# Mean and variance of two layer norms from the aggregate instruction

### What does this kernel compute?

```python
def _layernorm(x, axis=-1, eps=1e-05):
    m = jnp.mean(x, axis=axis, keepdims=True)
    v = jnp.var(x, axis=axis, keepdims=True)
    return (x - m) / jnp.sqrt(v + eps)

x = L0_attn_hidden                              # (1, 1024, 256)
x = _layernorm(x + _L0_attn_ref(x, ...), axis=-1)
x = _layernorm(x + _L0_ffn_ref(x, ...), axis=-1)
```

### What was edited?

In `moments`, difference, sum, square and scaling of the two half-row statistics go; a `bn_aggr` for each tile writes mean and variance side by side into one small tile, and one operation adds epsilon. The semaphore that counts the parts goes up by one a call instead of three, and the normalizations read the mean from the new tile.

```diff
--- before.py
+++ after.py
@@ -124,7 +124,7 @@
             return ctx.enter_context(nc.semaphore(name))
 
         def moment_tiles(name, n):
-            return {k: sb(f"{name}_{k}", [P, n]) for k in ("sum", "diff", "m2", "sq", "mean", "var", "m2n")}
+            return {"mean_var": sb(f"{name}_mean_var", [P, n, 2]), "var": sb(f"{name}_var", [P, n])}
 
         bank = [ctx.enter_context(nc.psum_tensor(f"bank{i}", [P, 512], F32)) for i in range(8)]
 
@@ -805,18 +805,13 @@
                             bank[STATE_BANK[j]][lo:hi, c * P + lo:c * P + hi], ALU.mult, ALU.add)
                 last.then_inc(S_ready, 1)
 
-            def moments(g, stat, m, n, eps, parts_done, var_ready):
-
-                nc.vector.tensor_tensor(m["diff"][:], stat[:, :, 1], stat[:, :, 4], ALU.subtract)
-                nc.vector.tensor_tensor(m["m2"][:], stat[:, :, 2], stat[:, :, 5], ALU.add)
-                nc.vector.tensor_tensor(m["sum"][:], stat[:, :, 1], stat[:, :, 4], ALU.add).then_inc(parts_done, 1)
-                dve.wait_ge(parts_done, 3 * g + 1)
-                nc.vector.scalar_tensor_tensor(m["sq"][:], m["diff"][:], 0.25, m["diff"][:], ALU.mult, ALU.mult)
-                nc.vector.tensor_scalar(m["m2n"][:], m["m2"][:], 1.0 / n, eps, ALU.mult,
-                                        ALU.add).then_inc(parts_done, 1)
-                dve.wait_ge(parts_done, 3 * g + 2)
-                nc.vector.tensor_tensor(m["var"][:], m["sq"][:], m["m2n"][:], ALU.add).then_inc(var_ready, 1)
-                nc.vector.tensor_scalar(m["mean"][:], m["sum"][:], 0.5, None, ALU.mult).then_inc(parts_done, 1)
+            def moments(g, stat, m, eps, parts_done, var_ready):
+
+                for j in range(J):
+                    last = nc.vector.bn_aggr(m["mean_var"][:, j], stat[:, j])
+                last.then_inc(parts_done, 1)
+                dve.wait_ge(parts_done, g + 1)
+                nc.vector.tensor_scalar(m["var"][:], m["mean_var"][:, :, 1], eps, None, ALU.add).then_inc(var_ready, 1)
 
             def centre_v():
 
@@ -866,15 +861,15 @@
                     last = nc.vector.bn_stats(stat1[:, j], a[:, j])
                 last.then_inc(stat1_done, 1)
                 dve.wait_ge(stat1_done, g + 1)
-                moments(g, stat1, m1, C, LN_EPS, mv1_done, var1_ready)
+                moments(g, stat1, m1, LN_EPS, mv1_done, var1_ready)
 
             def norm1(g, a):
                 dve.wait_ge(rs1_ready, g + 1)
-                dve.wait_ge(mv1_done, 3 * g + 3)
+                dve.wait_ge(mv1_done, g + 1)
                 dve.wait_ge(yT_psum, g + 1)
                 dve.wait_ge(res2_ready, g + 1)
                 for j in range(J):
-                    last = nc.vector.tensor_scalar(y[:, j], a[:, j], m1["mean"][:, j:j + 1], rs1[:, j:j + 1], ALU.subtract,
+                    last = nc.vector.tensor_scalar(y[:, j], a[:, j], m1["mean_var"][:, j, 0:1], rs1[:, j:j + 1], ALU.subtract,
                                                    ALU.mult)
                 last.then_inc(y_ready, 1)
 
@@ -938,14 +933,14 @@
                     last = nc.vector.bn_stats(stat2[:, j], a[:, j])
                 last.then_inc(stat2_done, 1)
                 dve.wait_ge(stat2_done, r)
-                moments(r - 1, stat2, m2, C, LN_EPS, mv2_done, var2_ready)
+                moments(r - 1, stat2, m2, LN_EPS, mv2_done, var2_ready)
 
             def norm2(r, a, j0=0, j1=J):
                 dve.wait_ge(rs2_ready, r + 1)
-                dve.wait_ge(mv2_done, 3 * r)
+                dve.wait_ge(mv2_done, r)
                 dve.wait_ge(stored, 16 * min(r, G))
                 for j in range(j0, j1):
-                    last = nc.vector.tensor_scalar(outs[:, j], a[:, j], m2["mean"][:, j:j + 1], rs2[:, j:j + 1],
+                    last = nc.vector.tensor_scalar(outs[:, j], a[:, j], m2["mean_var"][:, j, 0:1], rs2[:, j:j + 1],
                                                    ALU.subtract, ALU.mult)
                 last.then_inc(out_ready, 1)
 
```

### What does the profiler show before the change?

How to read it: one execution, slowest core, us unless ns; L and a number is a source line. 1 busy time by engine, 2 the same in 40 slices (tenths; PEclk the granted TensorE clock), 3 DMA queues, 4 the chain that set the end, 5 groups by cost and what they waited for, 6 DMA issues and landing times.

```text
span 239.2 us, 3977 instructions
## 1 busy us (share of the span) xinstructions
PE 218.2 (91%) x1432; PEld 184.1 (77%) x1432; DVE 155.5 (65%) x344; ACT 90.1 (38%) x195; POOL 107.8 (45%) x114
## 2 busy tenths in 40 slices
PE   7998897998984999999999999998899799999992
PEld 5667566585654799897778898996689799868991
DVE  2299999668663499545984996255659944346333
ACT  2136721932344822602368334214162353113510
POOL 3073455697475657513731466220135645012441
PEclk9999999999999999999999999999999999999999
DMA  6903900010001100000011000000300000000101
GB/s 163 379 5 105 381 21 1 0 47 0 1 1 44 47 0 3 0 4 0 0 44 47 0 0 4 0 1 3 74 13 0 3 0 3 0 1 3 44 0 44
DMA packets 4931, 8.89 MB, mean 37 GB/s; under 512 B 593, under 2 KB 3249, under 8 KB 4529
## 3 DMA queue, kind: packets, MB, share of 16 engines
q1 hardware_dynamic: 4496, 8.39, 10.3%
q10 hardware_dynamic: 416, 0.25, 0.4%
HBM read 7.60 MB, written 1.05 MB: 36 GB/s over the span
## 4 chain that ended last, share of the span: by engine, by line
PE 28%; DVE 24%; issue 23%; POOL 14%; ACT 5%; DMA 3%; POOLq 0%; DVEq 0%; ACTq 0%
PE bank L1319 8%; DVE A L788 7%; DVE wdec L780 5%; PE bank L1332 4%; ACT A L559 3%; DMA xT<-xT_dram 3%; DVE h L925 2%; POOL x_k L382 2%; DVE rq L775 2%; PE bank L1159 2%; PE bank L1305 2%; PE bank L1287 2%; DVE xxx L739 2%; POOL wg_lo L417 2%; POOL x_r L382 1%
## 5 line engine op out<-in xcount | busy, mean ns | idle before, releaser
L395 POOL TENSOR_TENSOR kq<-kq,wdec 128x256 f32<-128x256 f32 x28 | 25.6, 916 | 44.2 <-PE bank L1208 44.2
L423 POOL TENSOR_TENSOR h_lo<-h,h_hi 128x256 fp32r<-128x256 f32 x32 | 28.7, 901 | 14.5 <-ACT h_hi L625 14.5
L1208 PE MATMUL bank<-rq,kq 128*128 128x128 f32 x224 | 31.3, 282 | 3.6 <-DVE rq L775 2.5
L1208 PEld LDWEIGHTS bank<-rq,kq 128*128 128x128 f32 x224 | 27.5, 190 | 7.5 <-DVE rq L775 5.3
L610 ACT ACTIVATE sg<-bank,wsu 128x256 f32<-128x256 f32 x32 | 15.1, 472 | 31.9 <-PE bank L1319 31.9
L775 DVE TENSOR_TENSOR rq<-rq,wdec 128x512 f32<-128x512 f32 x28 | 23.9, 853 | 2.5 <-PE bank L1208 2.5
L925 DVE SCALAR_TENSOR_TENSOR h<-bank,wsu,sg 128x256 f32<-128x256 f32 x32 | 15.3, 478 | 12.9 <-ACT sg L610 12.9
L748 DVE SCALAR_TENSOR_TENSOR mixed<-bank,vec,xx 128x256 f32<-128x256 f32 x40 | 17.1, 475 | 6.7 <-PE bank L1123 6.2
L1319 PE MATMUL bank<-xh_hi,wu_lo 128*128 128x256 f32 x64 | 20.4, 319 | 1.1 <-DVE h L925 0.8
L780 DVE TENSOR_TENSOR wdec<-wdec 128x256 f32<-128x256 f32 (+6 forms) x28 | 17.6, 629 | 2.6 <-ACT A L559 2.6
L1332 PE MATMUL bank<-wd_hi,h_lo 128*128 128x256 f32 x64 | 19.2, 300 | 0.0
(11 more groups left out here) (137 smaller groups left out, 519.7 us busy)
## 6 DMA issues: line engine op xcount, KB each, us to landing
wdownT<-wdown_dram SPq DMA_DIRECT2D x1, 1024.0 KB, 7.4
wup<-wup_dram SPq DMA_DIRECT2D x1, 1024.0 KB, 6.6
wgate<-wgate_dram SPq DMA_DIRECT2D x1, 1024.0 KB, 9.8
xtok<-xtok_dram SPq DMA_DIRECT2D x4, 256.0 KB, 3.2
xT<-xT_dram SPq DMA_DIRECT2D x3, 257.0 KB, 3.2
out_dram<-outs SPq DMA_DIRECT2D x3, 256.0 KB, 2.2
const<-const_dram SPq DMA_DIRECT2D x1, 417.0 KB, 8.0
xT<-xT_dram SPq DMA_DIRECT2D x1, 256.0 KB, 3.9
```

What stands on the lines that cost most here:

```text
L395: nc.gpsimd.tensor_tensor(kk, kk, ww, ALU.mult).then_inc(k_scaled, 1)
L423: nc.gpsimd.tensor_tensor(hs[1][:, it], h[:, it % HB], hs[0][:, it].bitcast(F32), ALU.subtract).then_inc(hl_ready, 1)
L1208: last = nc.tensor.matmul(bank[LEVEL_BANK[n % 2]][:, a * Q:(a + 1) * Q].rearrange("p (e b l) -> p e b l", e=2, l=Ln), kq[:, g % 2, c, j * ...
```

### What were the times without the change?

| what | before |
|---|---|
| median of 3 runs | 243.9 us (242.67 to 244.82) |
| profiled execution, its own time | 241.42 us |
| its span in the trace | 239.2 us |
| busy: TensorE, VectorE, ScalarE, GpSimd | 218.2, 155.5, 90.1, 107.8 us |
| granted TensorE clock | 0.998 |

### Faster or slower?

The kernel now needs 1.2% less time.

| what | before | with the change |
|---|---|---|
| median, same chip | 243.66 us, 4 runs (242.67 to 244.82) | 240.5 us, 4 runs (239.43 to 241.3) |
| ratio, 95% interval | | 0.9884 [0.9836, 0.9931] |
| profiled execution, its own time | 241.42 us | 241.3 us |
| its span in the trace | 239.2 us | 239.1 us |
| VectorE busy, instructions | 155.5 us, 344 | 150.9 us, 308 |

The kernel is 3.2 us faster by the medians (1.2%; the interval is 0.7 to 1.6%), but the two profiled executions differ by only 0.1 us. So the spans can't be subtracted as they stand; the stages have to be.

A forecast was written before the change was run, and what follows sets the result against it. A chain of dependent work through VectorE, GpSimd and TensorE, no engine alone, bounds the kernel around the layer norms. Gains 1.5 + 0.34 + 0.2 = 2.0 us, less later waits 1.9, take 243.9 to 242.0 us, between 240.7 and 243.8.

The forecast's parts named there:

- turns 1 and 2: Both norms back to back on VectorE, reciprocal root on the chain: 0.42 + 0.34 us each turn, 1.5 us in all.
- the first turn: Its call delays the mixes of turn 2 by up to 0.4 us; half counted, 0.2 us.
- The cost of the aggregate: In each call, aggregates cost what neighbouring small operations do: variance 0.34 us sooner, VectorE free about 0.42 us sooner.
- The last call: The very last call, between the last matmul and the store, brings 0.34 us.
- No gain in turn 3: Turn 3's normalization needs the residual at 209.38 us, which waits for TensorE, so its first call brings nothing.
- The strongest way to the other side: An aggregate costs 0.4 us, a call grows by about 0.4 us; with five on the chain, about 245.9 us.

### Why was the prediction right, and what it missed?

The forecast was 242.0 us with a range of 240.7 to 243.8, from a time before of 243.9 us. The measured ratio, 0.9884, makes 241.1 us of those 243.9, inside the range; the median itself came at 240.5, 0.2 us below it, beside a median before of 243.66. A change within 1% had been given a chance of 0.60 and "faster by over 1%" 0.33; measured is 1.2% faster, with an interval (0.7 to 1.6%) that holds both. The direction was right. The mechanism of the forecast, less work on VectorE between dependent steps of the chain, holds for 1.2 us of the gain; the larger part, 1.47 us, came from something that the forecast did not see. The gain was forecast as 1.9 us; the traces put it at 2.66 and the medians at 2.6 and 3.2. That the forecast came as near as this is in part luck: turns 1 and 2 were put at 1.5 us and gave 0.85, the first turn was put at 0.2 and gave 1.47, and the two errors offset each other in part. Term by term:

- **The cost of the aggregate.** It was assumed to cost what other tiny operations cost, the addition to start 0.27 us and end 0.43 us after the first one. Measured: 0.29 and 0.46 us, two aggregates in 0.25 us. VectorE is free 0.36 us sooner instead of 0.42. Right.
- **The last call, 0.34 us.** Measured 0.33. Right.
- **No gain in turn 3.** The residual there waits for TensorE. The trace with the change ran 0.18 us behind the one before at turn 2's y and 0.21 us behind it at this residual, so nothing was gained between them. Right.
- **Turns 1 and 2, 0.76 us each.** Two calls a turn were counted, the whole time of one (0.42 us) and the earlier variance of the other (0.34 us). Measured 0.36 and 0.49. In turn 1, y came 0.84 us sooner on VectorE, but TensorE's queue holds the V projection (eight matmuls of another input) ahead of the transposes that need y. From the start of that projection to the start of the transposes it was 2.07 us before (123.25 to 125.32) and 1.73 with the change (124.27 to 126.00), where they wait for nothing: 0.34 us was all that could be gained there. In turn 2 the residual of the first norm now waits 0.15 us for the output projection, where before it waited for VectorE alone, so the first of the two calls gave only 0.15 us. The step that failed is that each call's whole saving was counted on the chain without asking how long TensorE would still have waited.
- **The first turn, 0.2 us.** This was the large miss: it gave 1.47 us, over half of the gain. The step that failed is that the prediction priced the call by the undisturbed one of turn 2 and halved it. The call was not like that one: it took 2.2 us (65.55 to 67.72), because the difference took 0.48 us beside one GpSimd operation (x_k, an input mix of turn 2), and the sum 1.24 us beside the next (wg_lo, a piece of a weight that is split), instead of 0.16 and 0.15. All later work of the turn, y among it, stood behind them.

The main cause of the measured outcome is therefore the first turn's call: two of its small operations stood held behind GpSimd's, and the aggregates in their place do not. It gives 1.47 of the 2.66 us. With the aggregates put into that call alone the kernel took 241.44 us against 243.17, 1.7 of 2.6 us. With them everywhere else it took 242.11, 1.1 us less. With the full change, but the three small two-tensor operations set ahead of the aggregates in that call, it took 241.83 instead of 240.56, although their own time is 0.23 us. With the old operations kept and GpSimd's operation moved out of the way instead, the sum took 0.15 us, and the kernel 241.75 against 243.01. The medians alone leave each of these sizes open by 0.8 us and more either way; in the traces the same steps are 1.47, 1.22, 1.38 and 1.07 us. The rest of the gain, 1.2 us, is VectorE's own time, less what TensorE's order took back.

The hold has a form. Held in the first turn were operations that read two tensors from SBUF (the difference, the sum), each to the end of a GpSimd operation that had begun before it. The one between them, the sum of squared deviations, reads two as well; it started at 65.95 us, 0.02 us ahead of wg_lo, and took 0.15 us. The aggregates, with one tensor read, ran beside x_k in 0.25 us as they do alone. The mixes, which read one tensor from PSUM and one from SBUF, took 0.87 us a pair beside wg_lo and without it. The first turn's call is not the only one touched, and reading one tensor does not free every operation. In turn 1 of the kernel before the difference of the second norm was held too, beside x_v, another of GpSimd's input mixes like x_k:

```profile
117.46 1.08 POOL L382 TENSOR_TENSOR x_v<-mixed,xT 128x512 f32<-128x512 f32 x1
118.03 0.53 DVE L810 TENSOR_TENSOR m_diff<-stat 128x2 f32<-128x2 f32 x1
```

and with the change the normalization of that turn, a `tensor_scalar` that reads one tensor from SBUF, took 1.60 us for its two tiles beside x_g (1.51 in the kernel before), where turn 2's took 0.73:

```profile
120.42 1.60 DVE L943 TENSOR_SCALAR outs<-res,m_mean_var,rs 128x256 f32<-128x256 f32 x2
120.45 1.09 POOL L382 TENSOR_TENSOR x_g<-mixed,xT 128x512 f32<-128x512 f32 x1
```

The Trainium skill, "SBUF — State Buffer", in its glossary row on the shared port pair and in the section "SBUF: two separate sides", says that VectorE and GpSimd share a pair of ports as an exclusive lock, taken for a whole instruction by whichever starts first, and that on VectorE's side operations in a two-port mode need it, and those with two SBUF inputs against a GpSimd operation that reads SBUF. The traces agree: 1.24 us ending with wg_lo, 0.48 us ending with x_k, both of which read SBUF, and no stretching of the one-tensor aggregates. The same page's section "Who interferes with whom" counts `tensor_scalar` among those that can run in a two-port mode. By that rule the addition of epsilon, a `tensor_scalar` too, could be held; it took 0.21 us in the first turn and 0.26 us in turn 1, where it ended at 119.59 us with GpSimd's x_v at 119.57, instead of 0.17, and the 1.60 us above fit it. Which mode these ran in no trace here shows. The row of the sum, 1.24 us, stood in the trace before the change; read with this rule it would have priced the first turn at over 1 us.

The strongest way to the other side, an aggregate of 0.4 us, did not happen: the longest of the eighteen took 0.18 us. That the spread of the start and of the clock explains the gain was ruled out by running the change once more: with the clock at its upper level the part of the span from x_w on (a GpSimd operation of the first turn, ahead of all that the change touches) was 2.66 us shorter than before.

What stays open: whether the fall of the clock to 1.2 GHz at the V projection is any likelier with the change. A mean clock below 0.995 is on record for 31 of 38 executions before and for 5 of 8 with the change, but only traces show where the clock fell: at the V projection in two of eight, one with the change and one with the old first call. All eight have TensorE idle for 2.3 us ahead of it. It was not tried to fill that gap.

### What carries over to other kernels?

Price a small operation by the very instance on the chain, not by the mean or by its quiet twin: a 0.15 us operation that takes 1.24 us in one place is worth more there than eight others together, and a neighbour on the other engine that ends within 0.03 us of it is a suspect, which moving that neighbour by a line can test. Where VectorE and GpSimd work side by side, replacing operations that read two tensors by one that reads one may be worth more than their own time says (1.47 us here, for 0.36), and moving GpSimd's long operation by a line may give most of the same (1.07 us here). For each saving, look up how long the next engine would have waited for it: its wait before bounds the gain. Take that wait from start to start: the row of turn 1's transposes said 0.18 us, as the ends of matmuls are modelled, and 0.34 was there to gain.

### Not expected of the hardware

- `bn_aggr` on six values a partition costs about what an element operation on two costs: 148 to 182 ns, 0.1 us from start to start, against 150 to 160 ns and 0.075 us.
- Executions differ by 2.5 us before the change can matter: x_w of turn 2 started at 63.74 to 66.21 us in eight traces, with the same instructions ahead of it in all of them; all edits lie behind it.
- The same eight matmuls, behind the same idle time of 2.3 us, took 1.97 us in six traces and 3.44 and 3.22 us in two, by the granted clock (0.58 over 3.5 us in the first of these).
